# Local attention pipeline: GpSimd's query chain one slot on, low parts of x on GpSimd, gated steps in other places of the slots

## What was changed

- POOL: in slot n it first finishes the queries of tile n+1 (power, add, scale), then the keys of tile n+2 (add, clamp, power, scale); before, it finished keys and queries of tile n+2 in slot n. The clamp of the queries of n+2 stays in slot n, with a small addition into `idle` ahead of each clamp.
- The low parts of x (`shifted_lo`) are subtracted on POOL, no longer on DVE.
- DVE: the rotation is cut in its cosine and sine halves; the queries' sums of squares come ahead of their rotation, and the residual of tile n moves to the start of slot n+1. The layer norm's statistics move up in their slot.
- PE, ACT and `Turns`: the feed-forward steps F, B, G, U and Y stand in other places, some behind the output projection; the values lie between the two halves of the keys' transposes.

```diff
-    WITH_FFN = ("p0 p1 F k0 k1 q0 q1 o0 o1 w".split(), "p0 p1 B G0 k0 k1 G1 q0 q1 G2 o0 o1 w".split(),
-                "p0 p1 U0 U1 k0 k1 U2 q0 q1 o0 o1 w".split(), "p0 p1 k0 k1 q0 q1 Y o0 o1 w".split())
+    WITH_FFN = ("p0 p1 F k0 k1 q0 q1 o0 o1 w B".split(), "p0 p1 G0 k0 k1 G1 q0 q1 o0 o1 G2 w U0".split(),
+                "p0 p1 k0 U1 k1 q0 q1 o0 o1 w U2".split(), "p0 p1 k0 k1 q0 q1 o0 Y o1 w".split())
 ...
         @block.tensor        # slot: v and k projected, p0, p1 and q projected as before, then
+                if f == 0: normed_in(region, layer, n)
+                if f == 1: gate_up(region, layer, n, 0, 1)
+                hats(region, layer, n, "k", 0)
+                if f == 2: gate_up(region, layer, n, 1, 0)
+                values(region, layer, n)
+                hats(region, layer, n, "k", 1)
+                if f == 1: gate_up(region, layer, n, 1, 1)
+                hats(region, layer, n, "q", 0)
+                hats(region, layer, n, "q", 1)
+                heads(region, layer, n, 0)
+                if f == 3: down(region, layer, n)
+                heads(region, layer, n, 1)
+                scores(region, layer, n)
+                if f == 1: gate_up(region, layer, n, 2, 1)
+                project_out(region, layer, n)
+                if f == 0: normed_back(region, layer, n)
+                if f == 1: gate_up(region, layer, n, 0, 0)
+                if f == 2: gate_up(region, layer, n, 2, 0)
 ...
         @block.scalar        # slot: v out, k squared, f 0: ffn_shift, p0, p1, f 0: F out, q squared, f 1: gelu 0,
                              #  k0, k1, f 1: gelu 1, q0, q1, f 2: shifted_hi, o0, o1, then
+                if f == 0: ffn_normalise(layer, n)
+                if f == 1: gelu(region, layer, n, 2)
+                halo(region, layer, n)
+                if f == 0: ffn_back(region, layer, n)
+                exponential(layer, n + 1)
 ...
         @block.vector
+                residual(region, layer, n - 1)
+                if f == 2: gated(region, layer, n - 1, 0)
+                if f == 3: gated(region, layer, n - 1, 2)
+                row_sums(layer, n)
+                rotate(layer, n + 2, "k", "cos")
+                rotate(layer, n + 2, "k", "sin")
+                norms(layer, n + 2, "k")
+                if f == 0: ffn_statistics(region, layer, n)
+                if f == 2: gated(region, layer, n, 1)
+                weighted(region, layer, n)
+                norms(layer, n + 2, "q")
+                rotate(layer, n + 2, "q", "cos")
+                if f == 0: ffn_offsets(layer, n)
+                if f == 3: ffn_out(region, layer, n)
+                rotate(layer, n + 2, "q", "sin")
+                subtract_maximum(region, layer, n + 1)
 ...
         @block.gpsimd        # count: number of chain steps done so far
+            def clamp(layer, n, what):
+                x = "kq".index(what)
+                pool.wait_ge(ss_done, START + 2 * (tile(layer, n) - START) + x + 1)
+                nc.gpsimd.tensor_tensor(idle[:, :], m.minus_half[:, 0:1], m.minus_half[:, 0:1], ALU.add)
+                nc.gpsimd.tensor_scalar(ss[:, x, :], ss[:, x, :], 1e-24, None, ALU.max).then_inc(pchain, 1)
 ...
+            def shifted_lo(layer, c, count):
+                pool.wait_ge(pchain, count)
+                pool.wait_ge(xs_upper, chunk(layer, c) + 1)
+                a, u = fat(c), c % 2
+                nc.gpsimd.tensor_tensor(xs_lo[0:64, u, :], m.xa[0:64, a + 1:a + 1 + CH], xs_hi[0:64, u, :], ALU.subtract)
+                nc.gpsimd.tensor_tensor(xs_lo[64:P, u, :], m.xa[64:P, a:a + CH], xs_hi[64:P, u, :], ALU.subtract)\
+                    .then_inc(xs_ready, 1)
+                pool.wait_ge(xs_ready, chunk(layer, c) + 1)
 ...
+                power(layer, n + 1, "q", count)
+                if shifted and n % 4 == 0: shifted_lo(layer, n // 4 + 1, count + 1)
+                add(layer, n + 1, "q")
+                normed(layer, n + 1, "q", count + 2)     # its hat is free when p0 of n - 1 is transposed
+                add(layer, n + 2, "k")
+                clamp(layer, n + 2, "k")
+                if f == 0: ...                           # rstd of the layer norm, as before
+                power(layer, n + 2, "k", count + 4)
+                clamp(layer, n + 2, "q")
+                normed(layer, n + 2, "k", count + 5)     # its hat is free when k1 of n - 1 is transposed
```

More of the change, by code:

```diff
@@ L664, in windowed_layers @@
         shift = sb("shift", [P, T4])
+        idle = sb("idle", [P, 1])
         psA = ps("psA", [P, W])
@@ L793, in transpose4, with hats @@
                 last.then_inc(tr_ps, 1)
[L795 to L804, removed]
+            def hats(region, layer, n, what, g):
+                u, x = (n + 1) % 2, (Q, K)[what == "k"]
+                pe.wait_ge(khat_done, START + 2 * (tile(layer, n + 1) - START) + 1 + (x == Q))
+                transpose4(take(region, layer, n, f"{what}{g}"), lambda j: hat[:, u, x, (4 * g + j) * P:(4 * g + j + 1) * P])
             def scores(region, layer, n):
@@ L855, in gate_up @@
                     pe.wait_ge(ffn_in, START + (layer + 1) * 48)
-                    pe.wait_ge(tr_act, turns.number(region, layer, n, "B", "act"))
+                    pe.wait_ge(tr_act, turns.number(region, layer, n - 1, "B", "act"))
                 dst = take(region, layer, n, f"{'UG'[gate]}{i}")
@@ L866, in down, with slot @@
                 last.then_inc(tr_ps, 1)
[L868 to L890, removed]
+            def slot(region, layer, n, project_next=True, scores_next=True, ffn=True, attend=True):
+                f = n % 4 if ffn else None
                 if project_next:
@@ L893, in slot @@
                     project(layer, n + 2, "k")
[L894 to L899, removed]
+                if attend:
+                    pe.wait_ge(exp_done, tile(layer, n) + 1)
+                    for g in range(2):
+                        transpose4(take(region, layer, n, f"p{g}"),
+                                   lambda j: prob[:, 4 * g + j, :, :].rearrange("p e j -> p (e j)"))
@@ L900, in slot @@
                 if project_next:
                     project(layer, n + 2, "q")
[L902 to L906, removed]
-                if scores_next:
[L908 to L913, removed]
+                if f == 0:
+                    normed_in(region, layer, n)
@@ new lines, in slot @@
+                if f == 1:
+                    gate_up(region, layer, n, 0, 1)
+                if scores_next:
+                    hats(region, layer, n, "k", 0)
+                if f == 2:
+                    gate_up(region, layer, n, 1, 0)
+                if attend:
+                    values(region, layer, n)
+                if scores_next:
+                    hats(region, layer, n, "k", 1)
+                if f == 1:
+                    gate_up(region, layer, n, 1, 1)
+                if scores_next:
+                    hats(region, layer, n, "q", 0)
+                    hats(region, layer, n, "q", 1)
@@ L914, in slot @@
+                if attend:
+                    heads(region, layer, n, 0)
+                if f == 3:
+                    down(region, layer, n)
+                if attend:
+                    heads(region, layer, n, 1)
                 if scores_next:
                     scores(region, layer, n)
+                if f == 1:
+                    gate_up(region, layer, n, 2, 1)
+                if attend:
+                    project_out(region, layer, n)
+                if f == 0:
+                    normed_back(region, layer, n)
@@ L916, in slot, with heads, project_out @@
+                if f == 1:
+                    gate_up(region, layer, n, 0, 0)
+                if f == 2:
+                    gate_up(region, layer, n, 2, 0)
+            def heads(region, layer, n, g):
+                pe.wait_ge(norm_done, tile(layer, n) + 1)
+                transpose4(take(region, layer, n, f"o{g}"), lambda j: o[:, 4 * g + j, :, :].rearrange("p e f -> p (e f)"))
+            def project_out(region, layer, n):
                 dst = take(region, layer, n, "w")
@@ L926, in _ @@
                     project(0, n, what)
-            hats("first", 0, -1)
+            for what in "kq":
+                for g in range(2):
+                    hats("first", 0, -1, what, g)
             scores("first", 0, -1)
@@ L934, in _ @@
             final = LAYERS - 1
[L935 to L939, removed]
+            for n in range(4, NT + 4):
+                slot("last", final, n, project_next=n + 2 < NT, scores_next=n + 1 < NT, attend=n < NT)
         @block.scalar
@@ L978, in shifted_hi @@
                     if region != "first":
-                        n = 4 * c - 5
-                        act.wait_ge(tr_dve, turns.number(region, layer, n - 4, "Y", "dve") if n > 7
+                        n = 4 * c - 6
+                        act.wait_ge(tr_dve, turns.number(region, layer, n - 3, "Y", "dve") if n > 6
```

(191 more changed lines are left out.)

## What the kernel has to compute

```python
def attn_layer(x, Wqkv, qs, ksc, Wo):
    q, k, v = jnp.split(x @ Wqkv, 3, -1)
    ...                                   # heads apart
    q = l2norm(q) * qs; k = l2norm(k) * ksc
    q = q * cos * scale + rotate_half(q) * sin * scale
    k = k * cos * inv + rotate_half(k) * sin * inv
    out = local_attention(q, k, v)        # softmax over this window of 32 and the one before
    return out.transpose(0, 2, 1, 3).reshape(b, n, INNER) @ Wo
def ffn_layer(x, g, bln, W1, b1, W2, b2):
    ...                                   # xn = layer norm of x
    a, gate = jnp.split(xn @ W1 + b1, 2, -1)
    return a * jax.nn.gelu(gate, approximate=False) @ W2 + b2
for i in range(DEPTH):                    # DEPTH = 6
    x = attn_layer(shift_tokens(x), Wqkv[i], q_scale[i], k_scale[i], Wo[i]) + x
    x = ffn_layer(shift_tokens(x), ln_g[i], ln_b[i], W1[i], b1[i], W2[i], b2[i]) + x
```

## Baseline

| | before |
|---|---|
| median of 3 runs | 3749.31 us (3748.22 to 3757.33) |
| profiled execution, own time / span | 3757.01 us / 3755.2 us |
| mean granted TensorE clock | 0.953 |
| busy: PE, DVE, ACT, POOL | 3181.9, 2607.6, 2009.8, 2377.5 us |
| same, share of the span | 85%, 69%, 54%, 63% |

### One profiled run, no edit

The page is one execution under the profiler, slowest core; times in us unless marked ns, Lnnn a source line. Parts: engine busy times, 40 slices in busy tenths (PEclk is TensorE's granted clock), DMA queues, the critical chain, the costliest instruction groups (busy, mean ns, idle before and its releaser), DMA issues. The chain is left out here.

```text
span 3755.2 us, 99957 instructions
## 1 busy us (share of the span) xinstructions
PE 3181.9 (85%) x39684; PEld 2030.4 (54%) x39684; DVE 2607.6 (69%) x3513; ACT 2009.8 (54%) x3078; POOL 2377.5 (63%) x1381
## 2 busy tenths in 40 slices
PE   5898989778888888888888888888838999999899
PEld 2444444366666666666666666666623444444377
DVE  3666766577776776777677667777555777777767
ACT  2555555445555555555555555555415666776533
POOL 3434444388877777687778777777506777777700
PEclk9999999989999999999999999999968999999999
DMA  1000000022222213222212222122100000000000
GB/s 39 8 5 5 5 7 5 31 64 75 54 63 73 54 51 86 53 55 59 76 49 56 64 72 58 52 64 53 52 3 4 3 3 3 3 3 3 3 21 28
DMA packets 87060, 137.47 MB, mean 37 GB/s; under 512 B 19761, under 2 KB 33969, under 8 KB 85809
## 3 DMA queue, kind: packets, MB, share of 16 engines
q1 hardware_dynamic: 86704, 132.31, 13.1%
HBM read 30.53 MB, written 1.05 MB: 8 GB/s over the span
## 5 line engine op out<-in xcount | busy, mean ns | idle before, releaser
L1265 POOL TENSOR_TENSOR b_t<-b_t 128x1024 f32<-128x1024 f32 x192 | 471.8, 2457 | 422.1 <-DVE b_ss L1130 404.4
L1268 POOL TENSOR_TENSOR b_rn<-b_ss,minus_half 128x16 f32<-128x16 f32 x192 | 563.5, 2935 | 16.0
L486 POOL TENSOR_TENSOR a_prob<-a_prob,a_scale 128x1024 f32<-128x1024 f32 (+1 forms) x192 | 278.2, 1466 | 407.3 <-DVE a_scale L537 207.2
L1270 POOL TENSOR_TENSOR b_hat<-b_t,b_rn 128x1024 f32<-128x1024 f32 x192 | 365.7, 1905 | 15.1
L1669 ACT ACTIVATE c_prob<-c_psS 128x2048 f32<-128x2048 f32 x128 | 240.4, 1878 | 215.4 <-DVE c_pairs L1779 134.9
L965 ACT ACTIVATE b_prob<-b_prob 128x1024 f32<-128x1024 f32 x96 | 101.7, 1060 | 433.6 <-DVE b_prob L1140 433.6
L792 PE MATMUL b_psC<-ident,b_hat 128*128 128x128 f32 x1536 | 239.5, 293 | 54.6 <-ACT b_hid L1022 13.3
L437 ACT ACTIVATE a_prob<-a_psS,a_nmax 128x512 f32<-128x512 f32 (+3 forms) x384 | 219.4, 580 | 118.9 <-DVE a_nmax L511 118.9
L1709 POOL TENSOR_TENSOR c_acc<-c_acc,c_pairs 128x1024 f32<-128x1024 f32 x96 | 228.2, 2377 | 82.9 <-DVE c_pairs L1779 82.9
L1550 PE MATMUL c_psS<-c_Q,c_K 64*128 64x512 f32 x1032 | 259.6, 622 | 3.8 <-ACT c_prob L1669 3.6
L1561 PE MATMUL c_psO<-c_prob,c_V 128*64 128x512 f32 x1024 | 246.3, 601 | 13.5 <-DVE c_heads L1768 13.5
(11 more groups left out here) (241 smaller groups left out, 7911.7 us busy)
## 6 DMA issues: line engine op xcount, KB each, us to landing
b_win<-b_v SPq DMA_DIRECT2D x576, 128.0 KB
b_win<-b_v SPq DMA_DIRECT2D x384, 64.0 KB
b_w_raw<-in_b_wqkv SPq DMA_DIRECT2D x6, 1536.0 KB, 8.2
b_wo<-in_b_wo SPq DMA_DIRECT2D x6, 512.0 KB, 3.5
e_w_gu<-in_e_gate_up SPq DMA_DIRECT2D x18, 128.0 KB, 2.1
b_w<-in_b_w SPq DMA_DIRECT2D x6, 341.0 KB, 3.0
a_wb<-in_a_wqkv SPq DMA_DIRECT2D x9, 192.0 KB, 2.3
a_wa<-in_a_wqkv SPq DMA_DIRECT2D x9, 192.0 KB, 2.3
```

Of the source, the lines that this page charges most:

```text
L486: nc.gpsimd.tensor_tensor(prob[:, i % 4, :, c * CH:c * CH + n], prob[:, i % 4, :, c * CH:c * CH + n], spread(scale[:, i % 2, c, :], 2, n), ...
L1265: nc.gpsimd.tensor_tensor(t1[:, x, :], t1[:, x, :], t2[:, x, :], ALU.add).then_inc(pchain, 1)
L1268: nc.gpsimd.tensor_tensor(rn[:, x, :], ss[:, x, :], m.minus_half[:, 0:H], ALU.pow).then_inc(pchain, 1)
L1270: nc.gpsimd.tensor_tensor(hat[:, u, 1 - x, :].rearrange("p (hp e f) -> p e hp f", e=2, f=DH), t1[:, x, :].rearrange("p (e hp f) -> p e hp ...
```

## Forecast, written ahead of the run

The prediction took PE to set the pace in the layers: 120 us of its waits vanish, less a fifth for new ones, so 95 to 100 us gained. Likeliest 3652 us, between 3590 and 3735.

## On the chip

Change in run time: -4.9%.

The changed kernel takes 3573.57 us (median of 4 runs, 3560.96 to 3577.21) against 3753.32 us before (4 runs): ratio 0.9508, 95% interval 0.947 to 0.9546, so 180 us less. The profiled execution has a span of 3572.5 us and a mean granted clock of 0.966.

The account below looks back on a forecast made before the run.

Parts of the forecast that it names:

- PE holds the pace in the layers: Inside the six layers PE is the busiest engine, 336.56 of 400 us, idle some 3.3 us of a 20.5 us slot.
- PE's own work stays the same, so a gain can only come out of its idle time: In the layers PE's work is unchanged, so only its idle time, some 3.3 us a slot, can shrink.
- Waits of about 120 us vanish, a fifth of that forms anew: Over the layers 120 us of PE's waits go; a fifth returns at the two psC banks, leaving 95 to 100 us.
- The largest waits belong to the feed-forward steps: PE's largest waits are feed-forward waits or come from the feed-forward steps: 87.3 us in 1200.
- GpSimd's chain is not what ends last: POOL's chain does not end last: it waits 263.5 us for DVE's sums of squares, 4.5 us a slot.
- The low parts add 5 us to every fourth slot of GpSimd: Subtracting low parts on POOL, at DVE's 2482 ns a half, takes it from 15.7 to about 17 us a slot.
- The way to the other side, queries late from GpSimd: If POOL finishes queries after PE reaches q0, POOL sets the pace: 1 us more a slot, about 3845 us; slower 0.17.

## Looking back

### Why the prediction was right in direction and too small

The main cause is a pair of late steps in every fourth slot, the first of which hid the second. DVE subtracted the low parts of x ahead of the maximum, which made the exponential late; GpSimd's power for the layer norm (rstd) stood behind both of its chains, which made the normalised tokens late. The change moves that power between the clamp and the power of the keys: "as before" in the diff holds for the instruction, not for its place. With the first removed alone (low parts on GpSimd) the kernel took 3735.75 us against 3760.64, and PE's wait only moved: for the exponential it went from 37.9 us in 1200 to nothing, for the normalised tokens from 23.8 to 61.6. Between the first and the last exponential of the layers PE then still idled 301.1 us, against 305.7. With the layer norm's steps moved as well, and nothing else of the change, it took 3643.14 us: 118 us less than before, about two thirds of the 180. From the other side, putting only the layer norm's steps back into the changed kernel cost about 66 us, part of it a wait for their transposes that the kernel before did not have. Putting only the low parts back cost about 5 us (ratio 0.9521 to the kernel before, against 0.9508), no clear difference: in the new order a late exponential costs little. The norm's steps were not moved with the low parts left on DVE, so how the 118 us divide between the two is not shown.

Point by point:

- *PE holds the pace in the layers.* Right: it was busy 1616 of 1922 us between the first and the last exponential, and is busy 1547 of 1736 after.
- *PE's own work stays the same, so a gain can only come out of its idle time.* This is the step that failed: it put the busy time at no change. The matmuls are the same, but their time is not: 69.2 of the 185.9 us saved in that stretch are busy time. With the 116.7 us of idle time alone the kernel would have come to about 3637 us (3753.32 - 116.7), inside the range of 3590 to 3735. After a wait of 4.16 us the granted clock was 0.50 (1.2 GHz), and eight transposes took 1.97 us instead of 1.03; over the stretch the clock rose from 0.95 to 0.98. By the granted clock in the traces PE was busy 169.6 us of the stretch at half rate before, and 59.7 us after. As work at half rate takes about twice as long, the clock accounts for about 55 of the 69.2 us, an estimate; the rest was not separated. The Trainium skill (TensorE: Matmul & The Clock Gate, "What's actually happening") has PE at 1.2 GHz when idle and at 2.4 GHz when busy; the trace shows both levels, 1.00 in 4 us in which PE was busy throughout and 0.50 in 4 us around the end of the wait, of which it was busy 3.18.
- *Waits of about 120 us vanish, a fifth of that forms anew.* Idle time fell by 116.7 us, 17 to 22 more than the 95 to 100 forecast. The four waits that the prediction counted (exponential, normalised tokens, gelu, evicted probabilities) went from 134.0 us in the stretch to 21.8, 112 less, so they were well sized. New waits did form, and more than a fifth: pauses inside the values and the scores grew by 33.0 us, and transposes waited 16.6 us for the evicted probabilities and 10.9 us for the attended values, where neither had a row before. That the sum still came out near 120 is luck: other small waits, which the prediction did not count, went as well.
- *The largest waits belong to the feed-forward steps.* Half right. The wait for the exponential was made by the low parts on DVE (with these alone on GpSimd it was gone), which the prediction priced as a load on GpSimd only.
- *GpSimd's chain is not what ends last.* Right for the chain: with its old order put back into the changed kernel the time was 3563.75 us, not slower. Wrong for what stood behind it: in the profile before, DVE waited 87.6 us in all for rstd, and the next row sums and rotations with it. In the changed kernel that wait is 2.0 us.
- *The low parts add 5 us to every fourth slot of GpSimd.* Oversized: DVE's time was taken, and on GpSimd the two halves last 1.19 and 1.28 us. DVE's were long where GpSimd worked beside them (2.38 and 2.79 us in the chunk shown). The Trainium skill (SBUF — State Buffer, "Who interferes with whom") says that a DVE instruction with two SBUF inputs contends with a GpSimd instruction that reads SBUF; the trace agrees in that DVE's second half took 0.69 us in another chunk, where GpSimd's addition had just ended, though GpSimd's power on 128x16 began beside it.
- *The way to the other side, queries late from GpSimd.* It did not happen: PE's waits for `hat`, the keys and queries that GpSimd finishes, come to 3.6 us in the whole stretch, with GpSimd busy 1540 of 1736 us.

What stays open: the kernel with both late steps removed still takes some 80 us more than the changed kernel with GpSimd's old order (3643.14 and 3563.75 us). That is what the rest of the change brings together: the places of gate, up and down, of the values and the residual, the order of DVE's norms and rotation, and smaller moves on ACT such as the upper parts of x one slot earlier. Which of them does was not tried.

### What to carry to other kernels

Where two late steps end at the same engine, taking away the first shows little (25 us here) and the pair much more (118 us), so follow a wait back through every engine's order, and after each removal look where the wait went. A short step with a long tail of dependants, like the 1 us power for rstd, belongs ahead of long work that nobody waits for yet. Count PE's waits with the slower clock that follows them: here busy time gave more than half as much as idle time.

### What the runs showed of the hardware that was not expected

In the changed kernel the largest waits of PE between the first and the last exponential of the layers have no releaser in the profile: 44.4 us in 32 pauses of up to 1.9 us inside the values and 36.1 us in 28 pauses inside the scores (20.8 and 26.7 us before). They are 80.5 of the 189.0 us that PE still idles. Their cause was not tried.
